# Routing of a mixture-of-experts layer in three parts instead of two, the first of them inside the last two attention steps, and a tile's row number read once

## The chip, the cores and the metric
One core of a Trainium2 chip runs the whole program. The metric is the device time of one execution in microseconds (us); lower is better. The engines are TensorE (PE in the profile, PEld for its weight loads), VectorE (DVE), ScalarE (ACT), GpSimd (POOL) and SyncE (SP), which here only issues DMAs. An engine name with a q, as SPq, is its instruction queue.

## The reference, cut to what matters
The model takes `x` and a context of shape (16 batches, 128 tokens, 128 features) through four layers. Each has an attention part and a feed-forward part. The feed-forward parts of the first three are mixtures of eight experts:

```python
# layer 0: top 2 of 8, gated experts with 256 hidden units
xf = layernorm(x).reshape(b * t, d)
scores = xf @ gate_w
topk_scores, topk_idx = jax.lax.top_k(scores, TOPK)
topk_probs = jax.nn.softmax(topk_scores, axis=-1)
weight = jnp.sum(jax.nn.one_hot(topk_idx, EXPERTS) * topk_probs[..., None], axis=1)
h = jax.nn.silu(jnp.einsum('td,edh->eth', xf, w1)) * jnp.einsum('td,edh->eth', xf, w2)
out_e = jnp.einsum('eth,ehd->etd', h, w3)
out = jnp.einsum('etd,te->td', out_e, weight)
# layers 1 and 2: top 1 of 8 by softmax(xf @ gate + bias), relu experts with 512 hidden units and biases
```

So 2048 tokens are each sent to two experts (layer 0) or one (layers 1 and 2). Layer 3 has a dense feed-forward part. Each attention ends with an output projection whose result is added to `x`.

## The kernel before, in words
Each engine has its own program, written out by hand; semaphores tie them together, and each engine works through its program in order. `lay` or `kind` 0, 1, 2 counts the layers with experts.

**Attention.** `attn_pe`, `attn_act`, `attn_dve` and `attn_pool` each hold a `body(s)` that `pipeline` calls for steps s. In step s, TensorE does column scores, maxima and probabilities times values of batch s, row scores of batch s+1, projections of batch s+3 and the output projection of batch s-1. The last steps (s.c from 12 to 16, with B = 16) are unrolled, and the routing of finished batches is put between their operations by conditions such as `s.static() and s.c == B - 1`. So "step 14" is s.c == B-2, in which batch 13 gets its output; "step 16" has only the output of batch 15 left.

**Routing.** Batches go in groups of four, g = 0 to 3. For a group, DVE computes statistics (`route_stats`), ACT the reciprocal root (`route_rstd`), DVE normalises into `F.rx` (`route_normalise`, line 1159), TensorE transposes it (`route_transpose`, line 973), ACT copies it (`route_keep`, line 1081 or 1082), and TensorE forms logits (`route_logits`, line 989, two passes for a batch as all float32 products have). Then a *part* of batches, 0 to 11 and 12 to 15 (`PARTS`), is handled: DVE chooses experts and writes a one-hot (`route_choose`, 14 operations in kind 0, 7 in kinds 1 and 2, each waiting for the one before), TensorE counts tokens for each expert (line 999), ACT copies the counts (line 1094), TensorE makes ranks (lines 1002 to 1004), DVE makes slots, the rows of the DRAM buffer `rows_in` (`route_slots`), and POOL sends each batch's normalised tokens there by one indirect DMA, two in kind 0 (`route_scatter`, line 1351). Rows of an expert are contiguous. Positions depend only on tokens of earlier batches, so a part can be done before the later ones exist.

In the kernel before, TensorE does the transposes of group 0 at the end of step 14, of groups 1 and 2 in step 15, and the logits of groups 0 to 2 in step 15. DVE chooses for the first twelve batches at the end of step 15; ranks, slots and the first scatters come in step 16; group 3 follows after it. Before its last part DVE also makes a table of tiles in `tiles`.

**Tiles.** Then 39 tiles (kind 0) or 23 (kinds 1 and 2) of 128 rows run through their experts: SP loads a tile (line 1381), TensorE transposes it (line 1014), multiplies it (line 1022), ACT and DVE apply the nonlinearity, TensorE multiplies again (line 1032), DVE copies the output to one of four buffers (line 1323 or 1325), and SP stores it (line 1386). POOL copies each tile's first weights (line 1364). SP issues eight loads ahead, then alternates load(j + 8) and store(j). Each reads its row number from the table in SBUF into a register (lines 1379 and 1384). After the last output of kinds 0 and 1 ScalarE starts the transfer of the next layer's weights (line 2370). When every store has landed, POOL fetches results back batch by batch (lines 483 and 499) and the next attention starts.

Of the kernel before, what the change touches and what calls it, by code (L numbers as in the profile page):

```python
# [30 lines left out]
B, T, D = 16, 128, 128  # L31
# [4 lines left out]
E = 8  # L36
# [31 lines left out]
FFN_COUNTS.update({"gate_step": [28, 14, 14, 0]})  # L68

# [101 lines left out]
def attn_pe(nc, pe, K, lay):  # L171
# [133 lines left out]
    def body(s):  # L305
        a, nx, n3, pr = s + 1, s + 2, s + 3, s + -1
        if s.exists():
            transpose_max(s)
            col_scores(s, 0)
        if a.exists():  # L310
            row_scores(a, 0)
        if n3.exists():
            transpose_x(n3)
        if s.exists():
            subtract_max(s, 0)
        if pr.exists():
# [29 lines left out]
        if s.static() and s.c == B - 2:  # L346
            wait(pe, K.qt_done, k0 + B)
            route_transpose(nc, pe, K, lay, 0)
        if s.static() and s.c == B - 1:
            route_logits(nc, pe, K, lay, 1)  # L350
            route_logits(nc, pe, K, lay, 2)

# [3 lines left out]
def attn_act(nc, act, K, lay):  # L356
# [53 lines left out]
    def body(s):  # L410
# [3 lines left out]
        if pr.exists():  # L414
            keep_heads(pr)
        if s.static() and s.c == B - 1:
            route_keep(nc, act, K, lay, 0)
        if s.static() and s.c == B:
            route_counts(nc, act, K, lay, 0)
        if n3.exists():  # L420
            keep_xT(n3)
        if s.exists():
            exp(s, 0)
            exp(s, 1)
        if s.static() and s.c == B - 1:
            route_keep(nc, act, K, lay, 1)
        if st.exists():
# [15 lines left out]
        if s.static() and s.c == B - 3:  # L443
            route_rstd(nc, act, K, lay, 2)
        if s.static() and s.c == B - 1:
            route_keep(nc, act, K, lay, 2)

# [65 lines left out]
def attn_dve(nc, dve, K, lay):  # L513
# [89 lines left out]
    def residual(s):  # L603
# [5 lines left out]
        nc.vector.tensor_tensor(K.yb[:, :], K.pM[:, 0:D], bias, ALU.add).then_inc(K.y_done, 1)  # L609
        if lay == 0 and s.static() and s.c == B - 1:  # L610
# [4 lines left out]
        if lay == 1 or (lay == 2 and s.static() and s.c == B - 1):  # L615
# [65 lines left out]
def attn_pool(nc, pool, K, lay):  # L681
# [46 lines left out]
    def body(s):  # L728
# [5 lines left out]
        if n3.exists():  # L734
            split_q(n3)
        if lay != 1 and not (s.static() and s.c == B) and pr.exists():
# [230 lines left out]
def route_transpose(nc, pe, K, kind, g):  # L967

    F = K.ffn[kind]
    wait(pe, F.xn_ready, g + 1)  # L970
    wait(pe, F.xT_done, g - 1)
    for b in range(GB):
        mm = nc.tensor.transpose(route_bank(K, g)[:, b * T:(b + 1) * T], F.rx[:, g * GB + b, :], K.ident[:, :])
    mm.then_inc(F.xT_ready.sem, 1)


def route_bank(K, g):

    return (K.pP, K.pN)[g % 2]


def route_logits(nc, pe, K, kind, g):
# [4 lines left out]
    for b in range(GB):  # L987
        n = g * GB + b
        mm = nc.tensor.matmul(K.pL[:, n * E:(n + 1) * E], F.rxT[:, g % 2, b * T:(b + 1) * T], F.gate, start=True, stop=True)
    mm.then_inc(F.l_ready.sem, 1)  # L990


def route_ranks(nc, pe, K, kind, part):

    use = 2 * kind + part + 1
    pos = K.pN[:, 0:T + E]
    onehot = K.oneh[:, :, :].rearrange("p b e -> p (b e)")
    wait(pe, K.r_onehot, use)
    nc.tensor.matmul(K.pL[:, 256:256 + T], onehot, K.onesb[:, :], start=True, stop=True).then_inc(K.r_cnt, 1)
    wait(pe, K.r_cnt_done, use)  # L1000
    wait(pe, K.ffn[kind].xT_done, 2 + 2 * part)
    nc.tensor.matmul(pos, K.cnt[:, :], K.blocks[:, :], start=True, stop=False, skip_group_check=True)
# [5 lines left out]
def routed_pe(nc, pe, K, kind):  # L1008
# [26 lines left out]

    wait(pe, K.r_slot, 2 * kind + 1)
    route_transpose(nc, pe, K, kind, 3)
    route_logits(nc, pe, K, kind, 3)
    route_ranks(nc, pe, K, kind, 1)
    for sem, count in F.raw:  # L1040
# [44 lines left out]
def route_keep(nc, act, K, kind, g):  # L1085
    F = K.ffn[kind]
    wait(act, F.xT_ready, g + 1)
    wait(act, F.l_ready, g - 1)
    affine(nc, K, kind, F.rxT[:, g % 2, :], route_bank(K, g)[:, :]).then_inc(F.xT_done.sem, 1)


def route_counts(nc, act, K, kind, part):
    wait(act, K.r_cnt, 2 * kind + part + 1)
    nc.scalar.copy(K.cnt[:, :], K.pL[:, 256:256 + T]).then_inc(K.r_cnt_done, 1)


def routed_act(nc, act, K, kind):
# [22 lines left out]
    route_keep(nc, act, K, kind, 3)  # L1120
    route_counts(nc, act, K, kind, 1)
    wait(act, F.d_ready, 2)
    if kind == 0:
# [39 lines left out]

PARTS = (slice(0, B - GB), slice(B - GB, B))


def route_choose2(nc, dve, K, part):
# [8 lines left out]
    rl, rh1, rh2, oneh = (t[:, p, :] for t in (K.rl0, K.rh01, K.rh02, K.oneh))  # L1176
    wait(dve, F.l_ready, (3, 4)[part])
    c = Chain(dve, F.gate_step, 0, 11)
    c.base += 14 * part
    logits = K.pL[:, 0:T].rearrange("p (b e) -> p b e", b=B)[:, p, :]  # L1180
    c.link(nc.vector.tensor_copy(rl, logits))
# [31 lines left out]
def route_choose(nc, dve, K, kind, part):  # L1213
# [12 lines left out]
    rl, rh1, rd, oneh = (t[:, p, :] for t in (K.rl, K.rh1, K.rd, K.oneh))  # L1226
    wait(dve, F.l_ready, (3, 4)[part])
    c = Chain(dve, F.gate_step, 0, 5)
    c.base += 7 * part
    logits = K.pL[:, 0:T].rearrange("p (b e) -> p b e", b=B)[:, p, :]  # L1230
    c.link(nc.vector.tensor_tensor(rl, logits, row(K.row({1: "bg1", 2: "br2"}[kind])), ALU.add))
# [9 lines left out]
def route_slots(nc, dve, K, kind, part):  # L1241
    if kind == 0:
        return route_slots2(nc, dve, K, part)

    F, p, use = K.ffn[kind], PARTS[part], 2 * kind + part + 1
    dve.wait_ge(K.r_pos, use)
# [10 lines left out]
def routed_dve(nc, dve, K, kind):  # L1257
# [71 lines left out]
    route_normalise(nc, dve, K, kind, 3)  # L1329
    route_choose(nc, dve, K, kind, 1)  # L1330
    route_slots(nc, dve, K, kind, 1)
    tiles()
# [12 lines left out]
def route_scatter(nc, pool, K, kind, part):  # L1345
    wait(pool, K.r_slot, 2 * kind + part + 1)
    wait(pool, K.ffn[kind].xn_ready, 3 + part)
    pool.wait_ge(K.zeroed, 16 * 5)
# [38 lines left out]

# [1127 lines left out]
```

## Time and profile before
| | |
|---|---|
| median of the runs | 1239.55 us |
| runs | 1239.5, 1239.55, 1245.32 us |
| the profiled execution | 1239.59 us |
| its span | 1237.8 us, 31073 instructions |
| mean granted clock of TensorE | 0.884 |
| busy: PE, DVE, ACT, POOL | 930.6, 736.1, 632.1, 664.3 us |
| routed part of kind 0: first scatter, first tile load, first tile store | 258.7, 301.8, 312.1 us |
| routed parts of kinds 1 and 2: first scatter | 555.0 and 809.95 us |

The profile is one execution recorded on the chip. Times in it are us from the start of the span, and a granted clock of 1 is TensorE's upper level. "Busy" is a sum over the span of stages with different limits, so it does not say what bounds one stage; the chain of waits does, followed back from the last instruction. In a timeline a bracket says how long the engine idled before, and what released it.

### The profile page before, as it was taken

The numbers are of one execution on the slowest core, as the hardware profiler recorded it, in microseconds if no ns is written. First come the engines' busy times: TensorE is split into PE (matmuls) and PEld (weight loads), VectorE is DVE, ScalarE is ACT, GpSimd is POOL, SyncE is SP. The second block draws the span as 40 slices with busy tenths as digits, with TensorE's granted clock in tenths as the row PEclk, the third lists the DMA queues.
The fourth block names the chain that finished last, engine by engine and source line by source line (L and its number), as shares of the span: only waits on it lengthen the run. The fifth ranks groups of instructions, "written<-read, shape, count | busy, mean of one in ns | idle before, by whom it ended". The sixth has DMA issues, their size and how long they took to land.

```text
span 1237.8 us, 31073 instructions
## 1 busy us (share of the span) xinstructions
PE 930.6 (75%) x9289; PEld 673.1 (54%) x9289; DVE 736.1 (59%) x2692; ACT 632.1 (51%) x1912; POOL 664.3 (54%) x907
## 2 busy tenths in 40 slices
PE   2637999831883688873937899929679999999968
PEld 2423556521873455653935666619536666566657
DVE  5845777650321577852426777634567777777655
ACT  2732666410431377741414566504257777777753
POOL 3734776356543888716547566255465454445520
PEclk9975999965997599975967999959889999999989
DMA  3081000001225110001271000012200000000001
GB/s 110 19 346 68 2 0 0 2 31 50 61 59 205 33 27 24 7 4 51 60 283 30 8 8 5 2 39 61 59 22 14 9 5 8 8 8 5 3 1 35
DMA packets 50357, 54.93 MB, mean 44 GB/s; under 512 B 7248, under 2 KB 43600, under 8 KB 49232
## 3 DMA queue, kind: packets, MB, share of 16 engines
q1 hardware_dynamic: 39840, 29.01, 7.4%
q10 hardware_dynamic: 6320, 16.30, 3.5%
q0 software_dynamic: 4096, 8.40, 2.2%
q8 instruction: 48, 0.79, 0.3%
q14 instruction: 53, 0.43, 0.1%
HBM read 34.02 MB, written 19.66 MB: 43 GB/s over the span
## 4 chain that ended last, share of the span: by engine, by line
PE 32%; POOL 20%; issue 19%; DVE 12%; SPq 5%; ACT 5%; DMA 3%; ACTq 1%; POOLq 1%; DVEq 0%
POOL shared L1778 5%; PE bank L1022 4%; POOL early L1772 3%; PE bank L217 3%; PE bank L1032 3%; PE bank L1465 3%; POOL rows_in L1351 3%; DVE shared L571 2%; PE bank L276 2%; POOL qs L689 1%; POOL ks L689 1%; SPq L1379 1%; DMA rows_in<-shared 1%; SPq L1386 1%; SPq L1384 1%
## 5 line engine op out<-in xcount | busy, mean ns | idle before, releaser
L1364 POOL TENSOR_TENSOR shared<-early,one 128x512 f32<-128x512 f32 x85 | 88.2, 1040 | 87.1 <-PE bank L1022 87.1
L400 ACT ACTIVATE shared<-bank 128x512 f32<-128x512 f32 x192 | 104.3, 595 | 50.7 <-PE bank L264 47.5
L1778 POOL TENSOR_TENSOR shared<-shared,rec 128x512 f32<-128x512 f32 x64 | 78.7, 1245 | 69.1 <-DVE rec L1672 69.1
L1594 ACT ACTIVATE shared<-bank,m 128x128 f32<-128x128 f32 x256 | 90.8, 380 | 45.6 <-DVE m L1667 45.5
L577 DVE TENSOR_REDUCE m<-bank 128x4 f32<-128x512 f32 x128 | 82.1, 683 | 38.4 <-PE bank L234 38.2
L1772 POOL TENSOR_TENSOR early<-early 128x1024 f32<-128x1024 f32 x32 | 61.0, 1905 | 76.5 <-ACT early L1571 76.5
L689 POOL TENSOR_TENSOR ks<-qkv,one 128x384 bf16<-128x384 f32 x96 | 69.4, 723 | 52.2 <-PE bank L208 33.8
L571 DVE CUSTOM_DVE_ANT_0 shared<-bank,amf 128x128 bf16<-128x128 f32 x256 | 56.8, 286 | 30.3 <-issue 30.3
L689 POOL TENSOR_TENSOR qs<-qkv,one 128x384 bf16<-128x384 f32 x96 | 69.1, 719 | 3.8
L276 PE MATMUL bank<-shared,vaug 128*32 128x128 f32 x1536 | 65.9, 288 | 1.8 <-ACT shared L400 1.4
L1667 DVE TENSOR_REDUCE m<-bank 128x4 f32<-128x512 f32 x64 | 41.2, 686 | 35.8 <-PE bank L1484 35.6
L1308 DVE TENSOR_SCALAR shared<-bank,b1s 128x128 f32<-128x128 f32 x92 | 28.1, 347 | 57.7 <-PE bank L1022 55.6
L386 ACT COPY shared<-bank 128x1024 bf16<-128x1024 bf16 x48 | 48.5, 1010 | 20.2 <-PE bank L200 20.0
L179 PE MATMUL bank<-consts,xn 128*128 128x128 f32 x48 | 17.4, 363 | 52.5 <-issue 18.5
L1594 ACT ACTIVATION_READ_ACCUMULATOR shared<-bank,m 128x1 f32 x256 | 55.9, 218 | 0.0
L234 PE MATMUL bank<-shared 64*128 64x128 bf16 x768 | 40.8, 229 | 16.6 <-ACT shared L390 6.6
L1081 ACT ACTIVATE grouped<-bank,cols 128x128 f32<-128x128 f32 (+1 forms) x43 | 21.0, 489 | 62.1 <-PE bank L1014 59.8
L1022 PE MATMUL bank<-early,shared 128*128 128x128 f32 x368 | 51.6, 286 | 0.0
L1351 POOL DMA_INDIRECT rows_in<-early,slot x32 | 31.2, 975 | 37.5 <-DVE slot L1254 28.4
L1032 PE MATMUL bank<-w,shared 128*128 x368 | 49.6, 278 | 2.0 <-DVE shared L1325 1.4
L1493 PE MATMUL bank<-consts,shared 128*128 128x128 f32 x256 | 40.3, 289 | 12.7 <-POOL shared L1778 12.6
L234 PEld LDWEIGHTS bank<-shared 64*128 64x128 bf16 x768 | 23.7, 98 | 47.2 <-issue 28.7
(349 smaller groups left out, 2824.8 us busy)
## 6 DMA issues: line engine op xcount, KB each, us to landing
rows_in<-w SPq DMA_DIRECT2D x4, 2048.0 KB, 14.7
rows_in<-shared SPq DMA_DIRECT2D x85, 64.0 KB, 1.6
ctx<-in_ctxT SPq DMA_DIRECT2D x64, 64.0 KB, 1.8
early<-in_w ACTq DMA_DIRECT2D x2, 2048.0 KB
w<-in_w ACTq DMA_DIRECT2D x2, 2048.0 KB
early<-in_w ACTq DMA_DIRECT2D x3, 1024.0 KB, 17.3
early<-rows_in SPq DMA_DIRECT2D x46, 64.0 KB, 1.8
extra<-rows_in SPq DMA_DIRECT2D x39, 64.0 KB, 1.8
```

Source lines behind the costliest of these rows:

```text
L276: mm = nc.tensor.matmul(K.pO[32 * a:32 * a + 32, u * T:(u + 1) * T], K.vaug[:, s.par, unit_head(u, a), :], K.pt[:, u % 2, a * T:(a + 1) * ...
L400: nc.scalar.activation(K.pt[:, u % 2, :], K.pC[u % 2][:, :], ACT.Exp).then_inc(K.exp_done, 1)
L571: op = nc.vector.tensor_tensor_reduce(K.masked[:, u, a, :], K.pS[u % 2][:, a * T:(a + 1) * T], K.amf[:, 0, :], 1.0, 3.0 * NEG, ALU.add, AL ...
L577: nc.vector.reduce_max(unit_max(K, u), K.pS[u % 2][:, :].rearrange("p (a k) -> p a k", a=G), AX.X).then_inc(K.smax_done, 1)
L689: return nc.gpsimd.tensor_tensor(out, x, one.to_broadcast(list(x.shape)), ALU.mult)
L1022: mm = nc.tensor.matmul(hidden_bank(K, j, hb), K.w1t[:, j % 2, hb * T:(hb + 1) * T], F.xtT[:, j % 2, :], start=True, stop=True)
L1032: mm = nc.tensor.matmul(K.pY[j % 2][:, 0:D], K.th[:, j % 2, hb, :], one_of(F.w3, e, hb), start=(hb == 0), stop=(hb == F.blocks - 1))
L1351: nc.gpsimd.indirect_dma_start(K.rows_in, bass.IndirectOffsetOnAxis(ap=slot[:, b:b + 1].bitcast(U32), axis=0), K.ffn[kind].rx[:, b, :], No ...
L1364: nc.gpsimd.tensor_tensor(K.w1t[:, j % 2, :], F.w1[:, bass.ds(e, 1), :].rearrange("p a n -> p (a n)"), K.one[:, :].to_broadcast([D, 4 * T] ...
L1594: op = nc.scalar.activation(K.pt[:, u % 2, a * T:(a + 1) * T], K.pS[u % 2][:, a * T:(a + 1) * T], ACT.Exp, bias=K.m[:, h:h + 1], accum_out ...
L1772: nc.gpsimd.tensor_tensor(K.sq3[:, which, :], K.qk3[:, which, :], K.qk3[:, which, :], ALU.mult).then_inc(K.sq_ready.sem, 1)
L1778: nc.gpsimd.tensor_tensor(p, p, K.rec[:, 4 * u:4 * u + 4].unsqueeze(2).to_broadcast([T, 4, T]), ALU.mult).then_inc(K.p3_ready.sem, 1)
```

## The change
Four things are done.

1. There are three parts: batches 0 to 7, 8 to 11 and 12 to 15. Counts, ranks, slots and scatters are made three times for a layer, `gate_step` and `d_ready` count accordingly.
2. The work of groups 0 to 2 moves to earlier places. TensorE transposes group 0 and group 1 in step 14 and makes their logits there; group 2 is in step 15. DVE chooses for part 0 at the end of step 14 and for part 1 at the end of step 15. Count, ranks, slots and scatters of part 0 are in step 15, of part 1 in step 16. The count becomes a function of its own, some operations ahead of the ranks.
3. All groups use one bank for the transposed values, and logits of groups 0 and 1 go to another bank than those of groups 2 and 3. The residual of batch 14 is added by DVE and no longer by POOL.
4. SP keeps the address that a tile's load used and uses it again for the store, which no longer reads the table.

```diff
-FFN_COUNTS.update({"l_ready": [NGR] * 3 + [0], "d_ready": [2, 2, 2, 0], "e_ready": [1, 1, 1, 0], "w_ready": [3, 2, 2, 0]})
+FFN_COUNTS.update({"l_ready": [NGR] * 3 + [0], "d_ready": [3, 3, 3, 0], "e_ready": [1, 1, 1, 0], "w_ready": [3, 2, 2, 0]})
...
 (attn_pe, body)
+        if s.static() and s.c == B - 2:
+            wait(pe, K.qt_done, k0 + B)
+            wait(pe, K.kt_done, k0 + B)
+            route_transpose(nc, pe, K, lay, 0)
+        if s.static() and s.c == B - 1:
+            route_transpose(nc, pe, K, lay, 2)
         if s.exists():
             subtract_max(s, 0)
         if pr.exists():
             transpose_heads(pr)
+        if s.static() and s.c == B - 1:
+            route_count(nc, pe, K, lay, 0)
         if n3.exists():
             project(n3)
         if a.exists():
             row_scores(a, 1)
-        if s.static() and s.c == B - 1:
-            wait(pe, K.smax_done, 4 * (k0 + B))
+        if s.static() and s.c == B - 2:
             route_transpose(nc, pe, K, lay, 1)
         if s.exists():
             probs_v(s, 0)
             probs_v(s, 1)
+        if s.static() and s.c == B - 2:
+            route_logits(nc, pe, K, lay, 0)
         if s.static() and s.c == B - 1:
-            route_logits(nc, pe, K, lay, 0)
-            route_transpose(nc, pe, K, lay, 2)
+            route_ranks(nc, pe, K, lay, 0)
         if s.static() and s.c == B:
-            route_ranks(nc, pe, K, lay, 0)
+            route_count(nc, pe, K, lay, 1)
+            route_ranks(nc, pe, K, lay, 1)
         if pr.exists():
             transpose_o(pr)
...
         if pr.exists():
             out_project(pr)
+        if s.static() and s.c == B - 2:
+            route_logits(nc, pe, K, lay, 1)
+        if s.static() and s.c == B - 1:
+            route_logits(nc, pe, K, lay, 2)
...
 (attn_act, body)
+        if s.static() and s.c == B - 2:
+            route_keep(nc, act, K, lay, 0)
         if s.static() and s.c == B - 1:
-            route_keep(nc, act, K, lay, 0)
+            route_keep(nc, act, K, lay, 2)
         if s.static() and s.c == B:
-            route_counts(nc, act, K, lay, 0)
+            route_counts(nc, act, K, lay, 1)
...
             exp(s, 1)
+        if s.static() and s.c == B - 2:
+            route_keep(nc, act, K, lay, 1)
         if s.static() and s.c == B - 1:
-            route_keep(nc, act, K, lay, 1)
+            route_counts(nc, act, K, lay, 0)
...
 (attn_dve, body)
             normalise_o(pr)
-        if s.static() and s.c == B:
-            route_slots(nc, dve, K, lay, 0)
+        if s.static() and s.c >= B - 1:
+            route_slots(nc, dve, K, lay, s.c - (B - 1))
...
         if s.static() and s.c == B - 2:
             route_normalise(nc, dve, K, lay, 2)
+            route_choose(nc, dve, K, lay, 0)
         if s.static() and s.c == B - 1:
-            route_choose(nc, dve, K, lay, 0)
+            route_choose(nc, dve, K, lay, 1)
...
 (attn_pool, body)
-        if s.static() and s.c == B:
-            route_scatter(nc, pool, K, lay, 0)
+        if s.static() and s.c >= B - 1:
+            route_scatter(nc, pool, K, lay, s.c - (B - 1))
...
+def route_scores(K, g):
+
+    return K.pT[:, T:2 * T] if g < 2 else K.pL[:, 0:T]
...
+def route_count(nc, pe, K, kind, part):
+
+    wait(pe, K.r_onehot, 3 * kind + part + 1)
+    if part == 0:
+        wait(pe, K.smax_done, 4 * B * (kind + 1))
+    onehot = K.oneh[:, :, :].rearrange("p b e -> p (b e)")
+    nc.tensor.matmul(K.pL[:, 256:256 + T], onehot, K.onesb[:, :], start=True, stop=True).then_inc(K.r_cnt, 1)
...
-PARTS = (slice(0, B - GB), slice(B - GB, B))
+PARTS = (slice(0, 2 * GB), slice(2 * GB, 3 * GB), slice(3 * GB, B))
...
 (routed_sp)
+    places = {}
 
     def load(j):
         row = sp.value_load(K.table[0:1, 0, j:j + 1], min_val=0, max_val=ROWS_OUT - T)
+        places[j] = K.rows_in[bass.ds(row, T), :]
         wait(sp, F.t_xT, j - 7)
-        sp.dma_start(F.rx[:, j % B, :], K.rows_in[bass.ds(row, T), :]).then_inc(K.xt_in[j % 8], 16)
+        sp.dma_start(F.rx[:, j % B, :], places[j]).then_inc(K.xt_in[j % 8], 16)
 
     def store(j):
-        row = sp.value_load(K.table[0:1, 0, j:j + 1], min_val=0, max_val=ROWS_OUT - T)
         wait(sp, F.t_y_done, j + 1)
-        sp.dma_start(K.rows_in[bass.ds(row, T), :], K.yt[:, j % 4, :]).then_inc(K.yt_out[j % 4], 16)
+        sp.dma_start(places.pop(j), K.yt[:, j % 4, :]).then_inc(K.yt_out[j % 4], 16)
```

## Rows read from the trace of the kernel before

**Rows 1.** The page, shares of the span that the last-ending chain spends by engine.
```profile
PE 32%; POOL 20%; issue 19%; DVE 12%; SPq 5%; ACT 5%; DMA 3%; ACTq 1%; POOLq 1%; DVEq 0%
```
**Rows 2.** Line 1351, scatters: count, ns min/median/max, first and last start in us.
```profile
L1351 POOL DMA_INDIRECT rows_in<-early,slot x32: 965/969/1046, 555.0 to 829.2; - x32
L1351 POOL DMA_INDIRECT rows_in<-extra,slot x16: 965/969/1162, 258.7 to 297.3; - x16
L1351 POOL DMA_INDIRECT rows_in<-extra x16: 965/969/979, 260.2 to 298.5; - x16
```
**Rows 3.** Timeline, end of kind 1's routing: start us, us, engine, line, operation.
```profile
565.78 0.17 DVE L1254 CAST slot<-rslot 128x4 int32<-128x4 f32 x1
...
568.83 0.17 DVE L1285 TENSOR_SCALAR table<-early 1x23 int32<-1x23 f32 x1
...
574.21 0.97 POOL L1351 DMA_INDIRECT rows_in<-early,slot  x1 [0.30 <-issue]
```
**Rows 4.** Chain of waits in kind 0's tile loop: start us, us, what.
```profile
309.40 0.11 PE bank L1014
...
310.85 0.11 PE bank L1014
...
331.53 0.27 SPq L1384
...
332.10 0.04 SPq L1386
...
333.74 0.28 SPq L1384
```
**Rows 5.** Chain of waits in kind 1's tile loop.
```profile
580.66 1.78 PE bank L1022 x8
...
585.90 0.89 PE bank L1022 x8
...
587.79 0.89 PE bank L1022 x8
```
**Rows 6.** Chain of waits at the ends of the three tile loops.
```profile
378.25 3.07 DMA extra<-rows_in
...
385.98 0.30 DVE shared L1323
...
388.59 5.71 DMA rows_in<-shared
...
628.60 6.34 DMA rows_in<-shared
...
864.95 3.64 DMA rows_in<-shared
...
882.87 1.53 DMA rows_in<-shared
```
**Rows 7.** Timeline at the ends of the tile loops of kinds 0 and 1.
```profile
386.30 0.42 ACTq L2370 DMA_DIRECT2D early<-in_w  x1
...
623.26 1.15 PE L1032 MATMUL bank<-w,shared 128*128 x8 [0.38 <-issue]
...
627.61 0.29 DVE L1325 TENSOR_TENSOR shared<-bank,b2s 128x128 f32<-128x128 f32 x1 [0.97 <-PE bank L1032]
```
**Rows 8.** Line 1386, the one store issued in 386 to 386.9.
```profile
DMA to landing us min/median/max: 4.7/4.7/4.7
```
**Rows 9.** Timeline, steps 14 and 15 (241: kind 0; 535 to 563: kind 1).
```profile
241.48 1.52 DVE L1159 TENSOR_SCALAR extra<-early,rmv,rrs 128x128 f32<-128x128 f32 x4
...
535.70 0.40 PE L264 MATMUL bank<-mT,sel 64*128 64x128 bf16 x8 [1.96 <-ACT mT L394]
...
549.02 1.95 PE L989 MATMUL bank<-gates,early 128*128 128x8 f32 x16
...
551.01 0.26 DVE L1231 TENSOR_TENSOR early<-bank,rows 128x96 f32<-128x96 f32 x1 [2.45 <-PE bank L989]
...
562.77 0.19 DVE L1231 TENSOR_TENSOR early<-bank,rows 128x32 f32<-128x32 f32 x1 [3.77 <-PE bank L989]
```

More of the change, by code:

```diff
@@ L345, in body @@
             probs_v(s, 3)
[L346 to L351, printed above, removed]
     pipeline(pe, body, 4, 1)
@@ L444, in body @@
             route_rstd(nc, act, K, lay, 2)
-        if s.static() and s.c == B - 1:
-            route_keep(nc, act, K, lay, 2)
     pipeline(act, body, 4, 1)
@@ L609, in residual @@
         nc.vector.tensor_tensor(K.yb[:, :], K.pM[:, 0:D], bias, ALU.add).then_inc(K.y_done, 1)
-        if lay == 0 and s.static() and s.c == B - 1:
+        if lay == 0 and s.static() and s.c >= B - 2:
             dve.wait_ge(K.y_done, k + 1)
@@ L614, in residual @@
             nc.vector.tensor_tensor(batch(K.x, s.n), batch(K.x, s.n), batch(K.x1, s.n), ALU.add).then_inc(K.x_done, 1)
-        if lay == 1 or (lay == 2 and s.static() and s.c == B - 1):
+        if lay == 1 or (lay == 2 and s.static() and s.c >= B - 2):
             dve.wait_ge(K.y_done, k + 1)
@@ L735, in body @@
             split_q(n3)
-        if lay != 1 and not (s.static() and s.c == B) and pr.exists():
+        if lay != 1 and not (s.static() and s.c >= B - 1) and pr.exists():
             residual(pr)
-        if s.static() and s.c == B:
-            route_scatter(nc, pool, K, lay, 0)
+        if s.static() and s.c >= B - 1:
+            route_scatter(nc, pool, K, lay, s.c - (B - 1))
         if lay == 1:
@@ L970, in route_transpose @@
     wait(pe, F.xn_ready, g + 1)
-    wait(pe, F.xT_done, g - 1)
+    wait(pe, F.xT_done, g)
     for b in range(GB):
-        mm = nc.tensor.transpose(route_bank(K, g)[:, b * T:(b + 1) * T], F.rx[:, g * GB + b, :], K.ident[:, :])
+        mm = nc.tensor.transpose(K.pP[:, b * T:(b + 1) * T], F.rx[:, g * GB + b, :], K.ident[:, :])
     mm.then_inc(F.xT_ready.sem, 1)
-def route_bank(K, g):
-    return (K.pP, K.pN)[g % 2]
+def route_scores(K, g):
+    return K.pT[:, T:2 * T] if g < 2 else K.pL[:, 0:T]
 def route_logits(nc, pe, K, kind, g):
@@ L988, in route_logits @@
         n = g * GB + b
-        mm = nc.tensor.matmul(K.pL[:, n * E:(n + 1) * E], F.rxT[:, g % 2, b * T:(b + 1) * T], F.gate, start=True, stop=True)
+        mm = nc.tensor.matmul(route_scores(K, g)[:, n * E:(n + 1) * E], F.rxT[:, g % 2, b * T:(b + 1) * T], F.gate, start=True, stop=True)
     mm.then_inc(F.l_ready.sem, 1)
+def route_count(nc, pe, K, kind, part):
[4 more added lines that the diff above has]
+    nc.tensor.matmul(K.pL[:, 256:256 + T], onehot, K.onesb[:, :], start=True, stop=True).then_inc(K.r_cnt, 1)
 def route_ranks(nc, pe, K, kind, part):
-    use = 2 * kind + part + 1
+    use = 3 * kind + part + 1
+    wait(pe, K.r_cnt_done, use)
+    wait(pe, K.r_slot, use - 1)
+    onehot = K.oneh[:, :, :].rearrange("p b e -> p (b e)")
     pos = K.pN[:, 0:T + E]
[L997 to L1001, printed above, removed]
     nc.tensor.matmul(pos, K.cnt[:, :], K.blocks[:, :], start=True, stop=False, skip_group_check=True)
@@ L1034, in down @@
         mm.then_inc(F.t_y.sem, 1)
-    wait(pe, K.r_slot, 2 * kind + 1)
     route_transpose(nc, pe, K, kind, 3)
     route_logits(nc, pe, K, kind, 3)
-    route_ranks(nc, pe, K, kind, 1)
+    route_count(nc, pe, K, kind, 2)
+    route_ranks(nc, pe, K, kind, 2)
     for sem, count in F.raw:
@@ L1088, in route_keep @@
     wait(act, F.l_ready, g - 1)
-    affine(nc, K, kind, F.rxT[:, g % 2, :], route_bank(K, g)[:, :]).then_inc(F.xT_done.sem, 1)
+    affine(nc, K, kind, F.rxT[:, g % 2, :], K.pP[:, :]).then_inc(F.xT_done.sem, 1)
 def route_counts(nc, act, K, kind, part):
-    wait(act, K.r_cnt, 2 * kind + part + 1)
+    wait(act, K.r_cnt, 3 * kind + part + 1)
     nc.scalar.copy(K.cnt[:, :], K.pL[:, 256:256 + T]).then_inc(K.r_cnt_done, 1)
@@ L1120, in routed_act @@
     route_keep(nc, act, K, kind, 3)
-    route_counts(nc, act, K, kind, 1)
-    wait(act, F.d_ready, 2)
+    route_counts(nc, act, K, kind, 2)
+    wait(act, F.d_ready, 3)
     if kind == 0:
@@ L1176, in route_choose2 @@
     rl, rh1, rh2, oneh = (t[:, p, :] for t in (K.rl0, K.rh01, K.rh02, K.oneh))
-    wait(dve, F.l_ready, (3, 4)[part])
+    wait(dve, F.l_ready, part + 2)
     c = Chain(dve, F.gate_step, 0, 11)
     c.base += 14 * part
-    logits = K.pL[:, 0:T].rearrange("p (b e) -> p b e", b=B)[:, p, :]
+    logits = route_scores(K, part + 1).rearrange("p (b e) -> p b e", b=B)[:, p, :]
     c.link(nc.vector.tensor_copy(rl, logits))
@@ L1226, in route_choose @@
     rl, rh1, rd, oneh = (t[:, p, :] for t in (K.rl, K.rh1, K.rd, K.oneh))
-    wait(dve, F.l_ready, (3, 4)[part])
+    wait(dve, F.l_ready, part + 2)
     c = Chain(dve, F.gate_step, 0, 5)
     c.base += 7 * part
-    logits = K.pL[:, 0:T].rearrange("p (b e) -> p b e", b=B)[:, p, :]
+    logits = route_scores(K, part + 1).rearrange("p (b e) -> p b e", b=B)[:, p, :]
     c.link(nc.vector.tensor_tensor(rl, logits, row(K.row({1: "bg1", 2: "br2"}[kind])), ALU.add))
@@ L1243, in route_slots @@
         return route_slots2(nc, dve, K, part)
-    F, p, use = K.ffn[kind], PARTS[part], 2 * kind + part + 1
+    F, p, use = K.ffn[kind], PARTS[part], 3 * kind + part + 1
     dve.wait_ge(K.r_pos, use)
@@ L1329, in routed_dve @@
     route_normalise(nc, dve, K, kind, 3)
-    route_choose(nc, dve, K, kind, 1)
-    route_slots(nc, dve, K, kind, 1)
+    route_choose(nc, dve, K, kind, 2)
+    route_slots(nc, dve, K, kind, 2)
     tiles()
@@ L1345, in route_scatter @@
 def route_scatter(nc, pool, K, kind, part):
-    wait(pool, K.r_slot, 2 * kind + part + 1)
-    wait(pool, K.ffn[kind].xn_ready, 3 + part)
+    wait(pool, K.r_slot, 3 * kind + part + 1)
+    wait(pool, K.ffn[kind].xn_ready, 2 + part)
     pool.wait_ge(K.zeroed, 16 * 5)
@@ L1356, in routed_pool @@
     F, n_tiles = K.ffn[kind], TILES_OF[kind]
-    route_scatter(nc, pool, K, kind, 1)
+    route_scatter(nc, pool, K, kind, 2)
     for sem, count in F.raw:
```

2 lines of the change are left out of this document (1 added, 1 removed).

## The prediction, made before the changed kernel was seen

> **What bounds the kernel now.** I read the page's chain first [rows 1]: no engine owns the span: TensorE has 32%, Pool 20%, and SP's own queue 5% although SP computes nothing. So I went stage by stage, through the chain and the timelines of the three routed parts (kind 0, 1, 2). All sums are made against the profiled execution: 1237.8 us span, 1239.6 with the 1.8 us around it, and the median of the runs shown is the same 1239.55.
>
> Kind 0 is a wait for Pool, then a loop bound by SP. Pool issues 32 scatters from 258.7 to 298.5 [rows 2], one per 1.28 us without a hole; in kind 1 sixteen of them run from 555.0 to 574.21, though the last slots are known at 565.95 and the table at 569.00 [rows 3]. SP loads the first tile 3.05 us after the last scatter starts. In the loop the chain of kind 0 is made of SP instructions alone: from one store's L1384 to the next is 2.21 us (331.53 to 333.74), while TensorE, where data lay ready, took a tile each 1.45 us (309.40 to 310.85) [rows 4]. In kind 1 the chain is TensorE's, 1.89 us a tile (585.90 to 587.79) [rows 5]: SP's 2.2 us matter little over 23 tiles, because eight were loaded ahead. The ends of the loops are stores: the last lands 5.71 us (kind 0), 6.34 us (kind 1) and 1.53 us (kind 2) after its issue [rows 6].
>
> **A store without its value_load.** A store runs L1384's load of the register (0.27), its arithmetic, its assert and their gaps, from 331.53 until L1386 begins at 332.10 [rows 4]: 0.57 us. What stays is L1386's own address work and the DMA; the load's copy of the same work stays too. If the kept address costs nothing new, a pair takes 2.21 - 0.57 = 1.64 us, still above TensorE's 1.45, so SP stays the bound and the whole saving counts. Bounds: 0 (the kept row number has to be moved or rebuilt, as dear as before) and 0.76 (2.21 down to TensorE's 1.45). I take 0.57, since those instructions are the ones removed.
> Kind 0: between the first load and load 38 lie stores 0 to 29, thirty of them; load 38 is issued at 378.25 and the output of tile 38 is ready at 386.28 [rows 6]. 30 x 0.57 = 17.1 us. TensorE's own floor lies just under that: 35 more tiles of 1.45 after 309.40 give 360.2 for the last transpose, SP gives 378.25 - 17.1 = 361.2 plus a landing of two to three.
> The end of kind 0: the store of tile 38 is issued 2.3 us after its data is ready, because SP is behind, into ScalarE's weight transfer begun at 386.30 [rows 7]; it lands at 394.30, 8.0 after 386.28. A prompt store is issued 0.1-0.2 after the data, beside that weight transfer. The store between 386 and 386.9 (at 386.4) was issued exactly so and took 4.7 us [rows 8]. So 0.15 + 4.7 = 4.85, a gain of 3.2. Bounds for the landing 1.53 and 6.34: gain 6.3 to 1.5.
> Kind 1: the loop is TensorE's. At its end DVE waited for stores late in their four buffers; TensorE stood 0.38 us before the down product at 623.26. Gain 0.5, bounds 0 and 2. Last store: data ready 627.90 [rows 7], landed 628.60 + 6.34 = 634.94; the same 4.85 gives 2.2 (bounds 0.5 and 5.3). What follows is Pool's queue of fetches, not a landing, so this passes on.
> Kind 2: the chain passes once through a store of 3.64 us (864.95) into DVE's buffer wait and back to TensorE [rows 6]; a store issued sooner removes it. I take 1.5 (0 to 3.6). The last store is prompt already (882.87): 0.
>
> The Trainium skill (DMA: Bandwidth & Descriptors, Queues, rings and completion order) says that each DMA engine takes queue rows in turn, a packet at a time. By it a store issued beside the weights would wait for a few packets of theirs at any moment, and the sum would keep the slow landing. The trace agrees: 1.53 us without weights, 4.7 and 5.71 beside them.
>
> **Scatters begun earlier.** Pool's count stays 32, 16 and 16, the price 1.27; only starts move. The first eight batches need their one-hot, count, ranks and slots inside step 15. I walked the queues.
> *Step 14.* TensorE gains four more transposes (some 0.6 us) and the logits of groups 0 and 1 (16 passes, 1.95), and its old transposes move ahead. The first four fall into a hole: at 535.70 it waits 1.96 us for ScalarE. ScalarE gains two copies of 0.6 (0.8 in kind 0) ahead of exponentials that probs_v waits for. DVE gains choose(0) at the end: 7 links at 0.25 in kinds 1 and 2 (between the 0.19 of 32 columns and 0.26 of 96) = 1.8 us, 14 links = 3.5 us in kind 0. Net: TensorE enters step 15 about 1.2 us late (kinds 1, 2) to 1.7 late (kind 0) [rows 9].
> *Step 15.* TensorE loses four transposes and 16 passes of logits (2.6) and gains count and ranks (0.9). The count waits for DVE's one-hot, and behind it in TensorE's queue stand probs_v, transpose_o and out_project, for whose result DVE's residual waits. Kind 1: one-hot at about 544.9, TensorE at the count at 545.7, no stall. Kind 0: the one-hot, 14 links behind the normalise that starts at 241.48 plus 1.9 late, comes at 248.5, and TensorE would be there at 247.0: 1.5 us stall. Ranks at 549.5-550.0, slots (1.25 for six operations) at 251.3, so Pool's first scatter at 251.6 against 258.7 [rows 2]. Gain 7.1, provided Pool never runs dry: 16 scatters last until 272, and slots(1) come near 258, slots(2) near 272 against the 282 at which Pool wants them. Bounds: 5 (each step another 1 us late) and 9.
> *Step 16, kinds 1 and 2.* Here not Pool but the last slots bound. The 12-batch choice began at 551.01 after 2.45 us of waiting for 16 passes of logits, and its sixth link at 0.29 each gave the one-hot at 552.7 [rows 9]; now it is four batches, after 8 passes. Shifted through step 15 these end near 549.7; six links of 0.22 give the one-hot at 551.05, and the transposes of heads that TensorE does before the count end at 551.6. So the count runs 1.1 us sooner than now, and everything to slots(2) moves with it: 564.8 for 565.95. Then four scatters: starts 1.3 apart, the last 4.2 after the slots, i.e. 569.1 for 574.21. Gain 5.1 (kind 1). Kind 2 has longer masks on TensorE in front: 4.9. Bounds for each: 1.5 (step 15 2.5 us later than I place it, slots late by as much) and 6.
> Residual of batch 14 goes from Pool to DVE: two operations of 0.3 in front of choose(1), beside the logits; nothing.
>
> Sum: kind 0 7.1 + 17.1 + 3.2 = 27.4; kind 1 5.1 + 0.5 + 2.2 = 7.8; kind 2 4.9 + 1.5 = 6.4. Together 41.6, so 1239.6 - 41.6 = **1198.0**. All low ends together with SP at 0.57: 5 + 17.1 + 1.5, 1.5 + 0 + 0.5, 1.5 + 0 = 27, 1212; high ends about 9 + 21 + 6.3, 6 + 2 + 5.3, 6 + 3.6 = 59, with not all at once, 1188.
>
> **Rivals.** (A) *The kept row number is not free* (address rebuilt or moved by register instructions as long as the 0.57). For it: L1386 has register work of its own from 332.10 on [rows 4]. Against: the load has to compute the same address and costs 2.21 / 2 in all. Gain falls by 17.1 and the 2 us of prompt last store: 1217.
> (B) *The waits in steps 14 and 15 eat what Pool wins.* TensorE, ScalarE and DVE take turns there; if each of the steps loses 3 us beyond my walk, slots come when they came before. For it: only in one place is there a hole of 2 us. Against: Pool idles from about 542 to 555. Gain falls by 17: 1215.
> (C) *Pool's descriptors stall beside DVE.* In kind 0 sixteen scatters would run beside DVE's work of steps 15 and 16; if each DVE operation blocked Pool, its busy time there, some 6 us, would come back: 1204. Against: the scatters already run beside DVE's choices and normalise, and none of the 32 of kinds 1 and 2 took over 1.05 us where the median is 0.97 [rows 2]. The Trainium skill (SBUF — State Buffer, Who interferes with whom) says that DVE's two-port forms of copy, cast and tensor_scalar lock Pool out of a port that it needs for descriptors. The trace does not show it for these shapes.
> (D) *Slower: TensorE stays at 1.2 GHz in the tile loops.* Each loop begins at the low level: the eight passes of L1022 take 1.78 us at 580.66 against 0.89 at 585.90 [rows 5]. If denser work kept it down, a tile would cost 3.6-3.8 us instead of 1.89, 1.8 more; from some 23 of the 46 tiles of kinds 1 and 2 on it eats the 41.6 us, all 46 would give about 1240 + 41 = 1281 at worst. Against: every loop rose within two tiles after 14 to 33 us of idleness, and this idleness only gets shorter.
>
> **From this the numbers.** Forecast 76%, A 9%, B 8%, C 3%, D 4% (slower). What the measurement can tell from no change is 0.5%, 6 us; only a mixture of A and B comes near it, 1%. So faster 0.95, same 0.01, slower 0.04. The range 1188 to 1214 holds the forecast and C and leaves out A, B and D, just under 2 in 10 with what they share with it.
>
> **What will show it.** SP's DMAs in kind 0's loop 1.64 apart per pair, no instruction of the store's value_load, first scatter near 251.6, 548.3 in the old clock for kind 1; after the loop the last store issued within 0.2 us of DVE's copy; sixteen scatters of kind 0 without a hole; in kinds 1 and 2 a hole before the last four, and SP's first load 3.1 us after the last of them starts. Wrong would be: a pair near 2.2 us (A), a first slot later than 256 (B), scatters over 1.4 apart (C), L1022's eight passes at 1.8 us in mid loop (D).

## The result and the profile after

The changed kernel takes **1188.36 us** (median of four runs, 1180.56 to 1192.3) where the kernel before takes 1239.53 beside it. The ratio is 0.957, 95% interval 0.951 to 0.964, a gain of 51 to 53 us (1186.6 if the ratio is applied to 1239.53; 1178.7 to 1194.6 by its interval). Forecast were 1198.0 and a range of 1188 to 1214: the sign was right and the saving on the stores was sized well, but the gain was put 10 us too low. The result lies at the edge of the range, by the ratio just outside it.

The page's chain, shares of the span by engine, of the changed kernel's profiled execution (1190.5 us, 1192.3 with what lies around it):

```profile
PE 38%; POOL 20%; issue 18%; DVE 13%; ACT 5%; DMA 3%; SPq 1%; ACTq 1%; POOLq 1%; DVEq 0%
```

SP's queue went from 5% to 1% and TensorE from 32% to 38% [rows 1]: SP bounds less of kind 0's tile loop than before. The same view in order of time, in that loop (start us, us, what):

```profile
345.41 0.11 PE bank L1031
...
346.86 0.11 PE bank L1031
...
350.05 0.33 SPq L1400
...
351.61 3.43 DMA extra<-rows_in
...
355.09 0.33 PE bank L1031
```

Where the chain before went through L1384 and L1386, a tile each 2.21 us [rows 4], it now goes in long stretches through the transposes of tiles, 1.45 us apart, and only between them and at the end through SP: the last transpose, at 355.09, waits for load 38. Load 38 is issued at 351.61, for 378.25 before [rows 6]: 26.6 us earlier, 9.3 from an earlier first load and 17.3 from thirty stores. SP's own pair cost 1.57 us in the median, a little less than the 1.64 forecast, but a few pairs took 2.0 to 2.4 us. The mean from load 8 to load 38 went from 2.24 to 1.66 us, 0.58 saved for each pair; what the longer pairs wait for was not looked into.

The scatters (count, ns min/median/max, first and last start in us), for [rows 2]:

```profile
L1368 POOL DMA_INDIRECT rows_in<-early,slot x32: 965/970/1074, 518.6 to 780.1; - x32
L1368 POOL DMA_INDIRECT rows_in<-extra,slot x16: 965/969/1162, 249.4 to 288.0; - x16
```

The first moved from 258.7 to 249.4, and one still takes 0.97 us, though half of kind 0's now run beside DVE's work of steps 15 and 16. All 32 of kind 0 took 39.85 us from the first start to the last (249.39 to 289.24), for 39.80 before (258.74 to 298.54).

The timeline where kinds 0 and 1 end, for [rows 7]:

```profile
359.62 0.29 DVE L1340 COPY shared<-bank 128x128 f32<-128x128 f32 x1 [0.76 <-PE bank L1049]
359.94 0.44 ACTq L2388 DMA_DIRECT2D early<-in_w  x1
...
362.46 1.01 POOL L492 DMA_INDIRECT grouped<-rows_in,slot  x1 [7.51 <-DMA rows_in<-shared]
...
590.77 0.33 SPq L1404 DMA_DIRECT2D rows_in<-shared  x1
590.78 0.44 ACTq L2388 DMA_DIRECT2D early<-in_w  x1
```

The chain of waits behind the second of them, for [rows 6]:

```profile
590.77 1.58 DMA rows_in<-shared
...
593.25 1.00 POOL grouped L508
```

This is the place of the largest miss. DVE's last output releases SP's store and ScalarE's weight transfer at the same moment. The two are issued within 0.01 us of each other, the store first in this view, and the store lands in 1.58 us, where it took 6.34 us before; in kind 0 the fetch starts 2.55 us after the output (362.46 less 359.91), where it took 8.94.

To see where the 47.3 us between the two profiled spans lie, I cut each trace at its first load and first fetch of each kind; all later tables use these cuts. In us:

| stretch | before | after | gain | forecast |
|---|---|---|---|---|
| start to first load, kind 0 (routing) | 301.82 | 292.51 | 9.3 | 7.1 |
| first load to first fetch, kind 0 (loop, last store) | 93.40 | 69.95 | 23.4 | 20.3 |
| to first load, kind 1 (routing) | 182.04 | 178.74 | 3.3 | 5.1 |
| to first fetch, kind 1 (loop, last store) | 58.57 | 52.05 | 6.5 | 2.7 |
| to first load, kind 2 (routing) | 196.38 | 189.87 | 6.5 | 4.9 |
| to first fetch, kind 2 (loop) | 53.08 | 52.22 | 0.9 | 1.5 |
| to the end | 352.5 | 355.2 | -2.7 | 0 |

### The profile page after: what moved, and what is told of

Its sections match the earlier page's. It is cut to its first block, busy times and chain, and to the rows that moved or that the text cites. A ratio compares the mean times of both kernels' runs of the same rounds, so it can differ in the third digit from the quotient of the medians.

```text
span 1190.5 us, 30812 instructions
## 1 busy us (share of the span) xinstructions
PE 924.3 (78%) x9301; PEld 674.2 (57%) x9301; DVE 748.5 (63%) x2735; ACT 633.1 (53%) x1915; POOL 663.5 (56%) x904
## 4 chain that ended last, share of the span: by engine, by line
PE 38%; POOL 20%; issue 18%; DVE 13%; ACT 5%; DMA 3%; SPq 1%; ACTq 1%; POOLq 1%; DVEq 0%
PE bank L1039 6%; POOL shared L1796 5%; PE bank L1049 5%; POOL early L1790 3%; PE bank L217 3%; PE bank L1483 3%; POOL rows_in L1368 3%; DVE shared L580 3%; PE bank L276 2%; POOL qs L699 1%; PE bank L234 1%; POOL ks L699 1%; PE bank L255 1%; PE bank L286 1%; PE bank L187 1%
## 5 line engine op out<-in xcount | busy, mean ns | idle before, releaser
L699 POOL TENSOR_TENSOR ks<-qkv,one 128x384 bf16<-128x384 f32 x96 | 69.5, 724 | 52.4 <-PE bank L208 33.7
L1325 DVE TENSOR_SCALAR shared<-bank,b1s 128x128 f32<-128x128 f32 x92 | 28.0, 346 | 51.2 <-PE bank L1039 51.2
L1039 PE MATMUL bank<-early,shared 128*128 128x128 f32 x368 | 52.2, 288 | 0.0
L234 PEld LDWEIGHTS bank<-shared 64*128 64x128 bf16 x768 | 23.8, 98 | 47.3 <-issue 29.8
L179 PE MATMUL bank<-consts,xn 128*128 128x128 f32 x48 | 17.3, 361 | 42.1 <-DVE xn L549 15.8
L1695 DVE COPY w<-bank 128x512 f32<-128x512 f32 x64 | 42.9, 688 | 10.8 <-PE bank L1511 8.3
```

What stands on the lines that cost most here:

```text
L234: mm = nc.tensor.matmul(K.pS[b][:, a * T:(a + 1) * T], K.qt[r, s.par, j, :], K.kt[r, s.par, j, :], start=(lay != 0 and a == 0), stop=(a == ...
L699: return nc.gpsimd.tensor_tensor(out, x, one.to_broadcast(list(x.shape)), ALU.mult)
L1039: mm = nc.tensor.matmul(hidden_bank(K, j, hb), K.w1t[:, j % 2, hb * T:(hb + 1) * T], F.xtT[:, j % 2, :], start=True, stop=True)
```

## The experiments

My theory after the traces: what was mis-sized most is the landing of the last stores of kinds 0 and 1, because a prompt store is not issued into the weight transfer but together with it, at most 0.01 us ahead.

**1. The address alone.** The kernel before, with this edit only:

```
     def store(j):
-        row = sp.value_load(K.table[0:1, 0, j:j + 1], ...)
         wait(sp, F.t_y_done, j + 1)
-        sp.dma_start(K.rows_in[bass.ds(row, T), :], ...)
+        sp.dma_start(places.pop(j), ...)
```

> The kernel before with one part of the change: a store of the tile loops uses the row address that its load has read. Routing stays in two parts. Theory R (the last store's landing is the step I mis-sized): from the traces of before and after, the loops give 17.3 + 1.1 + 0.7 and the ends of kinds 0 and 1 give 6.4 + 5.4, because the last store is then issued with the weight transfer and not after it has begun and lands in 1.6 us; 30.9 in all, 1208.6 us. First scatter of kind 0 stays near 258.7. Rival P (the prediction's own terms): 17.1 + 3.2 + 0.5 + 2.2 + 1.5 = 24.5, 1215, last stores landing in 4 to 5 us. Rival C (TensorE's clock): if steps 14 and 15 run at the full level here too, the earlier first scatter of the changed kernel owes part of its 9.3 us to a disturbance in the trace of before and not to the moved work.

Measured: 1208.32 us (before 1240.86 beside it), ratio 0.974 (0.970 to 0.978), a gain of 32.5. First load to first fetch took 68.94 us in kind 0 (93.40 before), 52.80 in kind 1 (58.57) and 51.20 in kind 2 (53.08): 24.5 + 5.8 + 1.9 = 32.2. The last store of kind 1, chain of waits of this kernel:

```profile
604.84 1.59 DMA rows_in<-shared
```

So the address is worth 32 us and not 24.5: theory R. The granted clock in 225 to 240 us was 0.74 here and 0.91 in the trace of before, with the same work in that stretch; the first scatter came at 260.6 us for 258.7, so the trace of before was not slow there, and rival C falls.

**2. The routing alone.** The changed kernel with the old `store` (the edit of 1, reversed).

> The changed kernel with its store reading the row number again, as before: only the three-part routing is left of the change. Theory R: what the routing gave in the traces, 9.3 (kind 0) + 4.3 (kind 1) + 7.2 (kind 2) = 20.8, less up to 2.7 that the trace of the changed kernel gave back at the start of layer 3: 1219 to 1222 us; the pair of SP's DMAs in kind 0 back at 2.2 us and the last stores of kinds 0 and 1 landing in 5 to 6 us again. Rival P (the prediction's terms): 7.1 + 5.1 + 4.9 = 17.1, 1222.5, with the first scatter of kind 0 near 251.6. If the sum of this gain and that of the address alone stays 5 us or more under the 51 of the whole, the two parts help each other and the terms don't add.

Measured: 1222.67 us, ratio 0.983 (0.978 to 0.988), a gain of 18.2. The two parts add: 32.5 + 18.2 = 50.7, against 51.2 for the whole. In kind 1 its chain again ends in

```profile
621.31 6.30 DMA rows_in<-shared
```

and first load to first fetch is 93.77 us in kind 0 and 58.55 in kind 1, as before the change.

**3. The weights held back, in the kernel before.** ScalarE waits for every store's landing ahead of `load_layer(1)` and `load_layer(2)`:

```
+            for n in range(4):
+                act.wait_ge(K.yt_out[n], 16 * uses_until(kind + 1, n, 4))
             load_layer(kind + 1)
```

> The kernel before, except that ScalarE waits for all stores of the tile loop to have landed before it issues the weight transfers of the next layer (kinds 0 and 1). Theory R: a store that is issued once those transfers run waits behind them: here the last store of kind 0 is still 2.3 us late but lands in about 1.6 instead of 5.7 (gain 4.1), that of kind 1 in 1.6 instead of 6.3 (gain 4.7); 8.8 in all, 1230.7 us, if the weights' delay of some 5 us costs nothing. Rival S (a store at a loop's end is slow of itself, by SP's queue or the write to memory): landings stay at 5 to 6 us and the time at 1239.5. Rival W: the landing falls, but the fetches behind it slow down by as much as the weights now run beside more of them: 1235 or above.

Measured: 1231.07 us, ratio 0.993 (0.990 to 0.996), a gain of 9.8. The chain at the end of kind 1, with the store unchanged and still late behind its data (0.85 us for 0.70):

```profile
627.36 1.53 DMA rows_in<-shared
```

1.53 us for 6.34 [rows 6]. Kind 0's first load to first fetch fell by 3.7 us (89.74) and kind 1's by 4.4 (54.16). The store of itself is fast; rivals S and W fall.

**4. The last store made late, in the changed kernel.**

```
         wait(sp, F.t_y_done, j + 1)
+        if j == n_tiles - 1:
+            sp.value_load(K.table[0:1, 0, j:j + 1], ...)
         sp.dma_start(places.pop(j), ...)
```

> The changed kernel with one more read of a row number by SP (0.4 to 0.6 us) between its wait for the last tile's output and the last store, in all three kinds. Theory R: the last stores of kinds 0 and 1 are now issued about half a microsecond after the weight transfer has begun, and land in 4.7 to 6 us instead of 1.6; with the read itself 0.5 + 3.1 to 4.4 each, and 0.5 in kind 2: 8 to 10 us more than the changed kernel's 1188.4, 1196 to 1199. Rival S (the landing does not hang on which of the two is issued first): landings 1.6, 1.5 us more in all, 1190.

Measured: 1200.46 us (1197.46 to 1210.04), ratio 0.968 (0.962 to 0.975), 12 us over the changed kernel. Kind 1 in its chain of waits: SP's read, then the store, then its landing.

```profile
599.09 0.27 SPq L1405
...
599.70 6.30 DMA rows_in<-shared
...
606.91 1.00 POOL grouped L508
```

and in its timeline the weight transfer that is now ahead of the store:

```profile
599.09 0.39 ACTq L2390 DMA_DIRECT2D early<-in_w  x1
```

Output to fetch took 7.84 us (599.07 to 606.91) for 2.50 in the changed kernel (590.75 to 593.25), and 8.16 in kind 0 for 2.55: 5.3 and 5.6 us, for a read of 0.6 us each. With 0.6 for kind 2's read that is 11.5 of the 12 us. A read too many on SP costs nine times its own duration there.

The DMA queues show where the time goes. In kind 1 of this kernel, from just after the store's issue (599.75 to 604.0 us; packets, MB, share of the 16 DMA engines; queue 10 carries ScalarE's transfers, queue 1 SP's):

```profile
q10 hardware_dynamic: 550, 1.13, 83.9%
q1 hardware_dynamic: 1, 0.00, 0.0%
```

and in kind 1 of the changed kernel, from the two issues on (590.78 to 592.35 us):

```profile
q10 hardware_dynamic: 30, 0.06, 35.9%
q1 hardware_dynamic: 144, 0.07, 15.9%
```

Issued together with the weights, the store had its packets through while ScalarE's queue had moved 30. Issued 0.6 us behind, SP's queue moved one packet in over 4 us while ScalarE's moved 550. So the late store waits before its packets start, and does not share the engines packet by packet. What holds it there is not shown, and no run issued the store by only 0.01 us behind the weights, so how small a lag is enough is known only down to the 0.1 us of [rows 8].

**5. The scatters of the first eight batches held until the slots of batches 8 to 11.**

```
-    wait(pool, K.r_slot, 3 * kind + part + 1)
+    wait(pool, K.r_slot, 3 * kind + max(part, 1) + 1)
```

> The changed kernel, but the scatters of the first eight batches wait for the slots of batches 8 to 11 as well; choosing, counting and ranking stay in three parts. Theory E (it is Pool's earlier start that brings the routing's gain in all three kinds): in the trace of the changed kernel the slots of part 1 come 6.3 us (kind 0), 4.6 (kind 1) and 5.5 (kind 2) behind those of part 0, and the scatters then run without a hole, where the changed kernel had holes of 0, 0.2 and 1.4 us; later by 6.3 + 4.4 + 4.1 = 14.8 us than the changed kernel's 1188.4: 1203, and little of the 18.7 us that routing brought is left. Rival L (the prediction's step for kinds 1 and 2, that the last slots bound there and a last part of four batches in the place of eight brings the gain by itself): only kind 0 loses, 6.3 us, 1195.

Measured: 1205.52 us (1202.16 to 1210.91; before 1239.55 beside it), ratio 0.971 (0.968 to 0.974), 15 to 17 us over the changed kernel. Its scatters of kind 0 that wait for slots first:

```profile
L1368 POOL DMA_INDIRECT rows_in<-extra,slot x16: 965/969/1162, 262.0 to 300.5; - x16
```

The first load of kind 0 came at 305.01, no sooner than before the change (301.82). A part of that is the clock of experiment 7 and not the edit: this trace too has 0.67 in 240 to 260 us. The slots of the first eight batches were ready at 255.3 and those of the next four 6.4 us later, so the hold cost kind 0 6.4 us, as expected, and 298.2 to 298.5 would be its first load without it. The routing stretches of kinds 1 and 2 were 183.11 and 193.49 us, where the kernel before has 182.04 and 196.38: nothing is left of the gain in kind 1, 2.9 us in kind 2. So Pool's earlier start carries the gain, theory E. My step for kinds 1 and 2, that the last slots bound and that a shorter last part brings the gain, was true only in part in kind 2. In the changed kernel's trace the last four scatters stand behind a hole of 0.17 us in kind 1 (0.47 idle, of which 0.30 is there between any two) and of 1.44 us in kind 2:

```profile
534.31 0.97 POOL L1368 DMA_INDIRECT rows_in<-early,slot  x1 [0.47 <-DVE slot L1271]
...
776.25 0.97 POOL L1368 DMA_INDIRECT rows_in<-early,slot  x1 [1.74 <-DVE slot L1271]
```

**6. The changed kernel once more.**

> The changed kernel once more, for its spread and for three things seen in only one trace. TensorE's clock: the changed routing ran at a granted clock of 1.00 and 0.88 (225 to 240 and 240 to 260 us) in the first trace and at 0.75 and 0.67 in that of the kernel with its routing alone, where the first scatter came 6.1 us later (255.5 for 249.4). If the level is by execution and not by kernel, this trace lies at either, with its first scatter near 249.4 or 255.3, and the runs spread over 1181 to 1192. If the changed kernel itself keeps the clock up, 249.4 comes back. Last stores of kinds 0 and 1: 1.6 us from issue to landing again by the theory of the order of issue; if ScalarE's transfer wins the race in this run, 4.7 to 6.3. The 2.7 us given back at the start of layer 3: chance if it is gone here.

Measured: 1190.08 us (1181.77 to 1195.83), ratio 0.960 (0.956 to 0.963). The last stores of kinds 0 and 1 were prompt again (1.65 and 1.61 us). The 2.7 us given back at the end are not the change's: in the first trace eight operations of line 516 took 3.82 us (from 901.38), in this one 2.18 (from 896.11), as in the kernel before, and the stretch to the end was 351.2 us. No cause was found for the longer ones.

**7. The clock in kind 0's last steps.** Six traces have the changed routing's first scatter untouched and differ in the granted clock of 240 to 260 us. This is the window 240 to 260 of the routing alone (busy us of PE, PEld, DVE, ACT, POOL with counts; then the granted clock, the DMA share and GB/s),

```profile
240.00:260.00 20.00, 17.80 (x169) 12.19 (x168) 11.68 (x52) 7.01 (x15) 4.53 (x6) 0.67 0.03 11
```

and of the changed kernel's second trace:

```profile
240.00:260.00 20.00, 12.85 (x173) 8.96 (x172) 14.73 (x72) 7.88 (x18) 7.94 (x9) 0.92 0.06 21
```

| kernel | clock 225-240, 240-260 us | first scatter | first load |
|---|---|---|---|
| changed, first trace | 1.00, 0.88 | 249.4 | 292.5 |
| changed, second trace | 0.77, 0.92 | 250.9 | 294.0 |
| changed, late weights (8) | 1.00, 0.87 | 249.3 | 292.4 |
| with row numbers read ahead (9) | 1.00, 0.91 | 250.7 | 293.0 |
| routing alone (2) | 0.75, 0.67 | 255.5 | 298.5 |
| late last store (4) | 0.95, 0.67 | 255.1 | 298.2 |

These kernels issue the same instructions until then, so the level goes by the execution. A low clock there goes with a first load some 4 to 6 us later; the three traces with the old routing have 0.84 and a first load at 301.8 to 304.3. Why it falls in some executions stays open. It can explain a part of the changed kernel's spread of 1181 to 1196.

Kind 1 shows the same. Counted from kind 0's first fetch, its first scatter came at 159.4 to 159.8 us with the old routing. With the new one it came at 151.6 to 152.8 in three traces (6, 4, 9), whose clock in the 10 us before it was 1.00, 0.79 and 0.89, and at 155.2 to 156.2 in three others (2, 8 and the changed kernel's first), with 0.54, 0.65 and 0.54. So routing gains 3 to 8 us there by the clock, and one trace does not price it.

**8. The weights held back, in the changed kernel** (the edit of 3).

> The changed kernel with ScalarE waiting for the landing of all stores before the next layer's weight transfers in kinds 0 and 1. Theory R: in the changed kernel the store is already issued ahead of them and lands in 1.6 us, so nothing is left to gain: 1188, within 3 us, and the weights 2 us later cost nothing, since the tile loops that need them begin over 150 us later. If in a part of the changed kernel's runs the weights win the race, the median falls by a few us, to 1184. Rival W (the weights' start matters): 1190 to 1194.

Measured: 1187.15 us (1182.81 to 1189.36), ratio 0.957 (0.954 to 0.960). No difference: the store wins the race with ScalarE in each of the traces in which it is prompt (the changed kernel's two, the address alone and 5), by 4 to 5 ns each time, and weights 1.6 to 1.7 us later cost nothing that can be told.

**9. Row numbers read ahead of the last scatter**, on top of 8:

```
+    for j in range(8):
+        read(j)
     sp.wait_ge(K.r_scattered, 16 * B * (kind + 2))
     for j in range(8):
         load(j)
```

> The kernel of the late weights with one more edit: SP reads the row numbers of the first eight tiles before it waits for the last scatter, and the first eight loads then follow with no read between them. The table stands 5 us before the last scatter lands. Expected by the theory that SP's read costs 0.5 to 0.6 us on the path at every place where SP is late: the first load 0.5 us sooner in each kind, and in kind 0 SP enters its loop up to 4 us sooner, of which TensorE's 1.45 us a tile against SP's 1.57 leaves 1 to 3 us; 0.5 + 0.5 in kinds 1 and 2. In all 2 to 4 us under the kernel of the late weights: 1185. Rival (the first loads are bound by the first tile's work at TensorE's low clock, not by SP): 0.5 each, 1187.

Measured: 1187.47 us (1179.48 to 1193.28), ratio 0.957 (0.954 to 0.961), no gain that can be told. The first load came 2.4 us after the last scatter's start in kind 0 (290.60 to 293.01; 3.3 in 8), but 3.7 in kind 1 (3.1 in 8) and 3.75 in kind 2 (3.05 in 8). There the table is late: in kind 1 the table is written at 531.65, and the last scatter starts at 532.65. From the table to the first load at 536.38 are 4.7 us, about eight reads of 0.55 to 0.6. My expectation had the table 5 us ahead of the last scatter's landing, as in the old order; with the earlier scatters it is 3 us. The 1 to 3 us expected of SP's earlier start in kind 0's loop were not there either: its first load to first fetch fell by 0.7 us (69.33 to 68.62). That fewer reads in kinds 1 and 2 would bring some 0.6 us there was not tried.

## Why the prediction missed by 10 us

By its own terms, with the mean of the traces that share the part in question (old routing: before, 1, 3; new routing: both of the changed kernel, 2, 4, 8; old store: before, 2; new store: both of the changed kernel, 1):

| step | forecast | measured |
|---|---|---|
| kind 0, scatters earlier | 7.1 | 8.2 (303.3 to 295.1), 10 or 5 by the clock |
| kind 0, stores and last store | 17.1 + 3.2 | 24.2 (93.6 to 69.4), of it 17.3 and 6.4 in the first trace |
| kind 1, routing | 5.1 | 4.9 (181.9 to 177.0) |
| kind 1, loop and last store | 0.5 + 2.2 | 6.1 (58.6 to 52.5) |
| kind 2, routing | 4.9 | 7.3 (196.0 to 188.7) |
| kind 2, loop | 1.5 | 1.7 (53.4 to 51.7) |
| sum | 41.6 | 52.4 |

**The step that failed** is the landing of the last store, the term 0.15 + 4.7 = 4.85 us in kinds 0 and 1. I wrote that a prompt store is "issued 0.1-0.2 after the data, beside that weight transfer", and took 4.7 us from the one store issued so [rows 8]. That row was a store issued 0.1 us *behind* the weights. The prompt one waits for the same event as ScalarE, is issued within 0.01 us of it, 0.02 to 0.03 us after the data, and lands in 1.6. With 1.6 us in both places the sum would have had 6.3 and 5.3 in the place of 3.2 and 2.2, and 1191.8; measured were 6.4 and 5.4. Both bounds had 1.53 in them, but I then cut the low end of the range to 1188, taking them for not all true at once. Experiments 1, 3 and 4 show it from three sides: a prompt store, no weights, a late store. Of the 10 us this step is 6.4; the largest part of the rest is the routing of kind 2 (7.3 for 4.9).

The Trainium skill (DMA: Bandwidth & Descriptors, Queues, rings and completion order) says that each DMA engine takes queue rows in turn, a packet at a time. I had taken it for the slow landing at any moment, though a few packets' wait is not 3 to 5 us. The traces agree with neither reading: behind the weights SP's queue moved one packet while ScalarE's moved 550 (experiment 4), and issued together with them the store landed in 1.58 us.

**The routing** summed to 17.1 forecast and 18.2 measured by runs (20.4 by the traces' means), but the terms shifted. A second step failed here, that in kinds 1 and 2 "not Pool but the last slots bound". In kind 1 they held Pool up by only 0.17 us in the first trace. That the mean of 4.9 us meets the forecast 5.1 is luck: the changed kernel's two traces alone give 3.3 and 7.2, by the clock. Kind 2 gained 7.3 for 4.9, outside the bounds of 1.5 to 6: the last slots bound for only 1.4 us, and its first scatter moved 8 us ahead (from 174.1 after the first fetch of kind 1 to 166.1). Kind 0's first scatter was walked with durations from a trace whose clock was 0.84 to 0.91 there [rows 9]; in the changed kernel's first trace, at a clock of 1.00, TensorE entered step 15 at 243.0 (242.9 before) and not 1.7 us later, and the first scatter came at 249.4, 2.2 us early; where the clock was 0.67 it came at 255.1 and 255.5, over 3.5 us late against the 251.6. So kind 0's 8.2 for 7.1 is a mean of two cases that lie on either side of the forecast. The stall that I had put before the count (1.5 us) is there in the first trace's timeline, 1.32 us in brackets:

```profile
246.84 0.23 PE L1009 MATMUL bank<-onesb,oneh 128*128 128x128 bf16 x1 [1.32 <-DVE oneh L1211]
```

**The address** came out as forecast in sum, thirty stores gave 17.3 us for 17.1, and in part by luck: a pair in the median fell by 0.64 us (2.21 to 1.57) and not 0.57, and a few longer pairs took 2 us of that back. The forecast had SP stay the bound. At 1.57 it is still slower than TensorE's 1.45, and load 38 still ends the loop, but the eight tiles loaded ahead let TensorE set the pace for more than half of it.

**The rivals.** A (kept row number not free) fell with the pair at 1.57. B (waits in steps 14 and 15 eat Pool's gain) fell: the wait at the count is there, 1.3 us, as the walk had it. Where the clock was 0.67, though, kind 0's first scatter (255.1 and 255.5) came close to the 256 that was to be its sign. C (Pool stalls beside DVE) fell: kind 0's 32 scatters took 39.85 us for 39.80, with a median of 0.97 us each as before, though the longest of one group took 1.09 for 0.98. D (low clock in the loops) fell: the passes of L1039 take 0.89 us in mid loop. The clock did matter, but in the last attention steps, where I had not looked for it.

## What to carry to other kernels

When two engines wait for the same event and each then issues a DMA, look at when each is issued: a small store that others wait for, issued together with a large transfer, landed in 1.6 us, and 0.1 to 0.8 us behind it in 4.7 to 6.6. So keep reads and other instructions out from between the wait and such a store. A duration taken from a row holds only for that row's order of issue, so look at what was issued before it and not only at what ran beside it. And where a walk through dependent operations ends in a time, give it ends from traces with a high and with a low granted clock.

## What the runs showed of the hardware

- A 64 KB store issued 0.1 us behind ScalarE's first weight transfer (2 MB) took 4.7 us to land, 0.6 to 0.8 us behind it 6.3 to 6.6, and 2.3 us behind it 5.7 to 5.9. Issued within 0.01 us of it, or without it, it took 1.53 to 1.66.
- For over 4 us after such a late store's issue, SP's queue moved 1 packet and ScalarE's 550.
- TensorE's granted clock in the same 20 us of one kernel's program (240 to 260 us) was 0.67 in some executions and 0.87 to 0.92 in others, with the first scatter 4 to 6 us later.
- Single DVE groups were longer in one execution than in the others (3.82 us for eight operations, 2.18 else); no cause was found.
